# Where a later batch's keys and values are projected inside the first cross attention

**Trace summary.** How to read it: one execution, slowest core, us unless ns; L and a number is a source line. 1 busy time by engine, 2 the same in 40 slices (tenths; PEclk the granted TensorE clock), 3 DMA queues, 4 the chain that set the end, 5 groups by cost and what they waited for, 6 DMA issues and landing times. The chain is left out here.

```text
span 4320.0 us, 67080 instructions
## 1 busy us (share of the span) xinstructions
PE 3461.5 (80%) x24892; PEld 2505.0 (58%) x24892; DVE 2726.2 (63%) x6665; ACT 2155.1 (50%) x4170; POOL 1134.7 (26%) x697
## 2 busy tenths in 40 slices
PE   3777897899577798789867779879976777987996
PEld 2445565677344465677634545567754454566774
DVE  2887653476788664357678766435767877633675
ACT  2874652343486464244457646324436855632442
POOL 1653530000264452000036355100004625510000
PEclk9997998899699899899979889989988988998997
DMA  6540012010353002000144300300015420020001
GB/s 221 78 58 34 18 49 70 9 31 21 62 67 70 12 20 102 15 16 24 33 62 61 66 20 12 117 1 24 16 33 73 71 44 20 20 109 1 24 16 34
DMA packets 107542, 197.89 MB, mean 46 GB/s; under 512 B 9378, under 2 KB 83532, under 8 KB 105292
## 3 DMA queue, kind: packets, MB, share of 16 engines
q1 hardware_dynamic: 107212, 193.46, 19.8%
HBM read 140.44 MB, written 0.52 MB: 33 GB/s over the span
## 5 line engine op out<-in xcount | busy, mean ns | idle before, releaser
L211 POOL TENSOR_TENSOR stat<-stat,weights 128x2 f32<-128x2 f32 x48 | 33.5, 698 | 2119.8 <-DVE stat L201 2023.5
L782 POOL TENSOR_TENSOR arena<-arena 128x1601 f32<-128x1601 f32 x124 | 445.7, 3594 | 339.1 <-DVE arena L831 339.1
L818 DVE TENSOR_SCALAR_CACHE_REDUCE arena<-scores_banks 128x1024 f32<-128x1024 f32 (+1 forms) x512 | 486.2, 987 | 45.4 <-PE scores_banks L593 44.7
L712 ACT ACTIVATE arena<-arena,small 128x1601 f32<-128x1601 f32 x256 | 418.6, 1635 | 130.2 <-DVE small L821 128.7
L2029 POOL TENSOR_TENSOR row_numbers<-row_numbers,weights 128x8 f32<-128x8 f32 (+1 forms) x224 | 377.3, 1685 | 368.0 <-DVE row_numbers L2077 364.9
L298 PE MATMUL bank_d<-arena,ctx_rows 128*128 128x128 f32 (+3 forms) x3536 | 423.0, 277 | 2.1 <-DVE weights L2493 2.1
L298 PEld LDWEIGHTS bank_d<-arena,ctx_rows 128*128 128x128 f32 (+1 forms) x3536 | 405.3, 192 | 2.9 <-DVE weights L2493 2.9
L593 PE MATMUL scores_banks<-arena,weights 128*128 128x512 bf16 (+1 forms) x1024 | 252.8, 345 | 111.9 <-DVE arena L818 90.0
L2076 DVE TENSOR_REDUCE row_numbers<-weights 128x8 f32<-128x512 f32 (+1 forms) x224 | 153.0, 683 | 198.8 <-ACT weights L1957 139.4
L314 ACT ACTIVATE arena<-arena,small 128x1601 f32<-128x1601 f32 x136 | 222.5, 1636 | 86.0 <-DVE small L349 85.7
L1886 PE MATMUL bank_d<-arena,weights 128*128 128x128 f32 (+2 forms) x1792 | 225.5, 280 | 13.8 <-DVE small L2127 6.7
(11 more groups left out here) (502 smaller groups left out, 8137.5 us busy)
## 6 DMA issues: line engine op xcount, KB each, us to landing
arena<-weights SPq DMA_DIRECT2D x256, 150.1 KB, 4.5
weights<-in_weights SPq DMA_DIRECT2D x8, 4096.0 KB, 12.1
ctx_cols<-in_ctxT SPq DMA_DIRECT2D x34, 800.5 KB, 5.6
ctx_rows<-in_ctx SPq DMA_DIRECT2D x34, 768.0 KB
arena<-weights SPq DMA_DIRECT2D x128, 100.1 KB, 4.6
arena<-in_experts SPq DMA_DIRECT2D x4, 3072.0 KB, 10.0
weights<-in_weights SPq DMA_DIRECT2D x1, 11791.0 KB, 42.9
arena<-in_ctxT SPq DMA_DIRECT2D x8, 800.5 KB
```

Of the source, the lines that this page charges most:

```text
L712: act.activation(buf(u, s), buf(u, s), ACT.Exp, bias=negmax_col(u, s), accum_out=first_total(u) if s == 0 else second_total(u)).then_inc(p ...
L782: pool.tensor_tensor(buf(u, 0), buf(u, 0), buf(u, 1), ALU.add).then_inc(weights.sem, 1)
L818: dve.tensor_scalar(buf(u, s)[:, a:e], M.psS[:, a:e], 1.0, None, ALU.mult, ALU.max, accum_out=max_col(u, s, p)).then_inc(used.sem, 1)
```

**Old kernel.**

| | value |
|---|---|
| median of three runs | 4322.62 us |
| the profiled execution: own time, span | 4321.74 us, 4320.0 us |
| busy: TensorE, VectorE, ScalarE, GpSimd | 3461.5, 2726.2, 2155.1, 1134.7 us |
| score maxima, L818 | x512, 486.2 us, 987 ns each |
| exponentials, L712 | x256, 418.6 us, 1635 ns each |
| GpSimd sum of the two sides, L782 | x124, 445.7 us, 3594 ns each |

**Reference program.**

```python
k = key @ kw.T + kb                       # (16, 1601, 128), made of the context
v = value @ vw.T + vb
q1, q2 = (q[..., :sd], q[..., sd:])       # per head: 8 channels, two halves of 4
k1, k2 = (k[..., :sd], k[..., sd:])
a1 = softmax(einsum('bhtd,bhsd->bhts', q1, k1) * SCALING)
a2 = softmax(einsum('bhtd,bhsd->bhts', q2, k2) * SCALING)
diff_weights = a1 - lam * a2
out = einsum('bhtd', diff_weights @ v) * (1.0 - LAMBDA_INIT)
```

**Patch.** Each engine's part of a quarter that was done at the end of unit u is now done in iteration u + 1. TensorE does it after the scores of side 0; ScalarE does a high part or a value ahead of the exponential of side 0 and a middle part behind it; VectorE does the rest behind the maximum of side 0 and ahead of the scaling of side 1. Of the value quarters, the pair that shares an iteration is now the third and fourth (the fourth has 65 positions), where it was the second and third. The order in which the three banks are used stays.

```diff
 C0_BESIDE = {9: [("k", 2, 0)], 10: [("k", 2, 1)], 12: [("k", 2, 2)], 13: [("k", 2, 3)],
-             14: [("v", 2, 0)], 15: [("v", 2, 1), ("v", 2, 2)], 16: [("v", 2, 3)],
+             14: [("v", 2, 0)], 15: [("v", 2, 1)], 16: [("v", 2, 2), ("v", 2, 3)],
              17: [("k", 3, 0)], 18: [("k", 3, 1)], 20: [("k", 3, 2)], 21: [("k", 3, 3)],
-             22: [("v", 3, 0)], 23: [("v", 3, 1), ("v", 3, 2)], 24: [("v", 3, 3)]}
+             22: [("v", 3, 0)], 23: [("v", 3, 1)], 24: [("v", 3, 2), ("v", 3, 3)]}
+
+def beside_unit(u):
+    return C0_BESIDE[u - 1] if u - 1 in C0_BESIDE else []
@@ TensorE
             for u in range(NU + 3):
                 if u < NU:
                     score(u, 0)
+                for what, b, c in beside_unit(u):
+                    project_beside(what, b, c)
                 if u < 2:
                     project_values(u)
...
                     spread_shares(b, banks[at % 3][:, T:2 * T]).then_inc(turned.sem, 1)
-                for what, b, c in C0_BESIDE[u] if u in C0_BESIDE else []:
-                    project_beside(what, b, c)
@@ ScalarE
             for u in range(NU + 3):
+                for what, b, c in beside_unit(u):
+                    if what == "k":
+                        high(b, c)
+                    else:
+                        move_beside(b, c)
                 if u < NU:
                     exponential(u, 0)
+                for what, b, c in beside_unit(u):
+                    if what == "k":
+                        middle(b, c)
...
-                beside = C0_BESIDE[u] if u in C0_BESIDE else []
-                for what, b, c in beside:
-                    if what == "k":
-                        high(b, c)
-                    else:
-                        move_beside(b, c)
                 if u < NU:
                     exponential(u, 1)
-                for what, b, c in beside:
-                    if what == "k":
-                        middle(b, c)
@@ VectorE
                 if u < NU:
                     maximum(u, 0)
+                for what, b, c in beside_unit(u):
+                    if what == "k":
+                        rest_of_high(b, c)
                 if 1 <= u <= NU:
                     second_share(u - 1)
...
-                for what, b, c in C0_BESIDE[u] if u in C0_BESIDE else []:
-                    if what == "k":
-                        rest_of_high(b, c)
```

**Outcome.** Run time stayed within half a per cent, down by 0.25%.

| | before | after |
|---|---|---|
| median | 4322.82 us (4320.95 to 4323.74, 8 runs) | 4310.59 us (4307.54 to 4319.8, 8 runs) |
| profiled execution: own time, span | 4321.74, 4320.0 us | 4311.01, 4309.4 us |
| the 32 units of the four rounds | 844.2 us | 828.3 us |
| everything else (span less the line above) | 3475.8 us | 3481.1 us |
| mean granted TensorE clock | 0.908 | 0.901 |

The ratio is 0.9975, with a 95% interval from 0.9965 to 0.9984: 12 us faster, where 4296 us, 27 us faster, was forecast. The third line is worked out from the timeline: from the start of the first unit's maximum to the start of the last one's, added over the rounds. In the kernel before, the first unit of the first round starts at 94.9 us of the span, not at about 102, and the last one at 304.3.

A forecast was written before the change was run, and what follows sets the result against it. VectorE was taken to set the pace in the 32 units; about 6.5 us of waits a batch, less some 2.5 us for unit 16's stack, was put at 3.5 us, 8 x 3.5 = 28 us: 4296 us, range 4280 to 4311.

The forecast's parts named there:

- Plain units of 5.64 us: In the 32 units, one without extra work starts 5.64 us after the one before, VectorE's operations back to back.
- A key quarter gives back about 0.9 us: VectorE's 1.30 us wait before a key quarter falls to about 0.3: about 0.9 us for each of three full quarters.
- The waits for scores behind a value quarter: VectorE's waits for scores that stood behind value quarters, 3.7 us a batch, go almost whole.
- unit 16 then waits 2.5 us for its stack: Units 14 and 15 shorten, the low-part chain (GpSimd's 3.28 us, then a copy) does not; unit 16 waits some 2.5 us.
- 3.5 us a batch, 28 us in all: Expected net gain over the later batches: 3.5 us each, 8 x 3.5 = 28 us.
- The forecast's other side: ScalarE delays the turned weights, the stack's copy lands late; each batch loses about 1.5 us net, 4335 us; slower, chance 0.03.

**Why the prediction was right about the waits and wrong about the time.**

**The main cause of the outcome.** The change makes the kernel 12.2 us faster (4322.82 to 4310.59), because it removes waits of VectorE, and not the 27 us forecast, because two small pieces of VectorE's work, which the change does not touch, now fall into, or deeper into, the time in which GpSimd adds the two sides of a unit, and are held until it has finished. The two pieces are the spread of the side 0 totals and the product that finishes a batch. The measured time lies just inside the slow end of the forecast range (4280 to 4311), but the gain is less than half of the one forecast. With those pieces left out of both orders, the change is worth 28.7 us (4285.46 to 4256.77), in the 32 units 32.5 us; with them it is 15.9 us there. The rows show the hold: the spread takes 20.1 us instead of 8.8 and the product 21.3 instead of 17.1, together 15.5 us more for the same instructions. Not all of that reached the units, and the difference of 16.6 us (32.5 less 15.9) holds something else too: 7.9 us of it lie in the units of the spread and the ones behind them, 3.8 in the units of the product, and 3.6 in unit 16, where TensorE fell to 1.2 GHz with the pieces and did not without them.

**What holds VectorE.** Run in a pause of GpSimd, the spread took 0.41 us and the product 0.2; in this order they take 1.8 and 1.77, and end with what GpSimd has under way. The Trainium skill, page "SBUF — State Buffer", section "SBUF: two separate sides", says that VectorE and GpSimd share one pair of SBUF ports as an exclusive lock: an operation of VectorE that reads two tensors of SBUF, or runs in a mode that uses two ports, waits for the whole of a GpSimd operation on SBUF that started first. The trace agrees: the product of two SBUF tensors takes 0.2 us beside an idle GpSimd and 1.77 us here, ending 0.07 us behind the sum; the maximum, which reads PSUM, keeps its 1.22 us beside a running sum. The spread and the scaling read one tensor each and were held as well; in which mode they ran stands in no row.

**Plain units of 5.64 us, VectorE back to back.** Right: units 3 to 8 and unit 12 have that pitch, from one start to the next, after the change too.

**A key quarter gives back about 0.9 us: 2.05 us of wait and work become 0.75 and a wait of 0.3.** Right. The wait is 0.26 us behind the maximum of side 0, and a unit with a quarter takes 6.66 us instead of 7.67 with the small pieces away, 1.0 us less.

**The waits for scores behind a value quarter, 3.7 us a batch, go almost whole, but unit 16 then waits 2.5 us for its stack.** The first half was right: with no wait for the low part and no low part made, units 15 and 16 take 5.64 us each. The size of the second half was nearly right, its mechanism wrong. Without the small pieces, units 14 to 16 together go from 20.65 to 19.84 us, 0.8 less. Unit 15 takes 2.74 us over a plain unit. But the prediction blamed the copy of the low part, and the copy is only 0.63 us of it: with the copy's wait taken away unit 15 took 7.75 us instead of 8.38, and with the low part not made at all 5.64. The other 2.11 us are the scaling of side 1, which takes 3.17 us instead of 1.06 since the low part (3.27 us on GpSimd) starts ahead of it. The old order had 0.8 us of this hold already. So it was in part luck that the size came out.

**3.5 us a batch, 28 us in all.** This is the step that failed. Its own terms, 6.5 us of waits less 2.5 for the stack, give 4.0 us a batch and 32 us, not 3.5 and 28, and 28 below 4322.62 is 4295, not 4296; in the 32 units and without the small pieces 32.5 us were measured, 4.1 a batch. What took 11.7 of the 16.6 us between that and 15.9 is a term that the sum put at nothing, the hold: it took each operation of VectorE that the change does not touch at its old duration. In the old order the spread ran at 214.33, behind the end of a sum at 213.46, because VectorE had just waited 1.3 us for the key quarter. That wait was removed, so in units 9 and 17 the spread ran into the sum and took 1.8 us instead of 0.4: of the 2.0 us that the quarter stopped costing there, 1.4 came back, and 0.4 of that was made up in the next unit. In units 13 and 21 the product lost 0.5 us more in the same way. The trace of the kernel before held the sign: a product of 128x64 that took 1.25 us and a scaling of 1.9 us beside the low part, where other units had 1.06:

```profile
183.71 1.25 DVE L848 TENSOR_TENSOR arena<-arena 128x64 f32<-128x64 f32 x1
...
194.91 1.87 DVE L831 TENSOR_SCALAR arena<-arena,small 128x1601 f32<-128x1601 f32 x1
```

**TensorE's clock was not in the sum.** While VectorE is held, TensorE stands (2.71 us in unit 15), and after the change it went on at 1.2 GHz: eight value products took 1.70 us instead of 1.14, the weighing 1.92 instead of 1.06, and unit 16 took 6.53 us in every round. How long it stood does not decide this alone. With the wait for the low part's stack taken away it stood 2.09 us ahead of unit 16 and 2.10 ahead of unit 24; it kept its clock in the first (5.64 us) and lost it in the second (6.94 us), in all four rounds. With the small pieces left out it stood 2.70 us ahead of unit 16 and kept the clock. In unit 24 of the kernel after the change the stand was 2.4 to 2.5 us in two rounds, which took 5.64 us, and 2.4 in the other two, which took 7.51. What decides is open. The clock may also be why the times after the change spread over 12 us and those before over 3; that was not tried.

**The layers behind the change do not hold still.** The part of the program outside the units took 3475.8 us before and 3481.1 after, 5.3 us more, with the same code; in the eight kernels profiled it lies between 3474.2 and 3487.4. Of the 5.3 us, 1.0 lie ahead of the first units, 1.8 behind those of the first round and 3.1 behind those of the last; the two stretches between take 0.3 us less each. In all, 762 us outside the units are at 1.2 GHz instead of 739, and 21.6 of these 23 us lie behind the units of the first and the last round. Without the small pieces the two orders differ there by 5.1 us (3480.1 and 3485.2). Which phases of the program fall into slow stretches was not controlled by any run, so this share of the shortfall is read and not shown by an experiment.

**The forecast's other side.** A slower kernel, through ScalarE delaying the turned weights, did not appear: ScalarE's busy time is nearly the same (2155.1 and 2150.9 us), and unit 12, right behind a key quarter, takes 5.64 us.

**What to carry to other kernels.**

When a wait of an engine is removed, ask what another engine finished during that wait, and look at the small operations that stood behind it as well as at the one that waited. An operation that is several times longer than its like, with no idle time before it, is a wait in disguise: compare its end with the ends of GpSimd's operations. To measure such a hold, leave the held operation out of both kernels; moving it changes which gap it fills, and here the old order had a gap for it and the new one had none.

**What the runs showed of the hardware that was not expected.**

- The hold goes by what is left of GpSimd's operation, not by the size of the held one. Half a spread, 64x64 values, takes 0.19 us, and 1.23 where 1.19 us of the sum were left; a product of 128x64 takes 0.2 us, and 1.77 where 1.70 were left. Moving both behind the next unit's maximum alone made the old order 26.6 us faster (4324.52 to 4297.96 on one chip), more than the change itself.
- A short operation of GpSimd right behind the sum holds VectorE again. The second half of the spread took 0.54 us instead of 0.19 in units 9 and 17, and ended at 156.74 us in unit 9, with GpSimd's next operation, the forming of a unit's queries, under way until 156.69. In unit 25, where no more queries are formed, it took 0.19 us. The addition behind the finishing product shows the same: 0.50 us in units 13 and 21, and 0.25 in unit 29.

```profile
156.07 0.62 POOL L780 TENSOR_TENSOR weights<-arena,weights 128x256 bf16<-128x256 bf16 x1
```

- The low part on GpSimd costs more through VectorE than through its own result: leaving it out gave 21.0 us in the units over the run that made it and did not wait for it, taking the wait for it away 7.1. Of these, 17.0 and 4.6 us lie in units 15 and 23 themselves; the rest is above all TensorE's clock in the unit behind one of them (5.2 us in unit 24 and 3.6 in unit 16).
